# Attention with four score banks and three single maxima banks, later map differences, and one-hot rows waited for tile by tile

**Profile.** How to read it: one execution, slowest core, us unless ns; L and a number is a source line. 1 busy time by engine, 2 the same in 40 slices (tenths; PEclk the granted TensorE clock), 3 DMA queues, 4 the chain that set the end, 5 groups by cost and what they waited for, 6 DMA issues and landing times. The chain is left out here.

```text
span 6348.0 us, 93303 instructions
## 1 busy us (share of the span) xinstructions
PE 5186.0 (82%) x30112; PEld 2784.6 (44%) x30112; DVE 3292.2 (52%) x4783; ACT 2604.8 (41%) x5102; POOL 1647.3 (26%) x1516
## 2 busy tenths in 40 slices
PE   6566459999977566499969799999989999988997
PEld 3455223333334455258943233333333333344797
DVE  6511447777726611331147677767767676534111
ACT  2311206766752311122223366666656665612221
POOL 1388211111101388343310111111111111002432
PEclk9678779999988687799989799999999999989998
DMA  3377451222122277509956112211211122021598
GB/s 99 101 149 149 129 143 32 60 59 74 45 72 81 86 150 149 129 0 304 323 175 192 48 36 54 50 39 36 59 46 38 42 55 45 15 66 38 182 331 282
DMA packets 499812, 660.52 MB, mean 104 GB/s; under 512 B 143488, under 2 KB 354496, under 8 KB 494176
## 3 DMA queue, kind: packets, MB, share of 16 engines
q1 hardware_dynamic: 371136, 504.38, 25.2%
q0 software_dynamic: 128256, 150.74, 12.2%
HBM read 489.33 MB, written 164.20 MB: 103 GB/s over the span
## 5 line engine op out<-in xcount | busy, mean ns | idle before, releaser
L1671 DVE TENSOR_REDUCE ea_mx<-ea_psA 128x1 f32<-128x1024 f32 (+7 forms) x1280 | 1315.5, 1061 | 480.7 <-PE ea_psA L1536 276.3
L1653 ACT ACTIVATE ea_pr<-ea_psB 128x512 f32<-128x512 f32 (+3 forms) x2560 | 1229.0, 535 | 804.9 <-PE ea_psB L1561 392.0
L1558 PE MATMUL ea_psB<-ea_qx,ea_kx 99*128 99x512 bf16 (+3 forms) x2560 | 781.4, 354 | 29.8 <-issue 21.8
L1533 PE MATMUL ea_psA<-ea_kx,ea_qx 99*128 99x512 bf16 (+3 forms) x2560 | 725.5, 361 | 75.1 <-DMA ea_kx<-in_c_k 44.0
L1671 DVE TENSOR_REDUCE ba_mx<-ba_psA 128x1 f32<-128x1024 f32 (+7 forms) x640 | 656.4, 1061 | 243.7 <-PE ba_psA L1536 145.4
L1653 ACT ACTIVATE ba_pr<-ba_psB 128x512 f32<-128x512 f32 (+3 forms) x1280 | 610.0, 535 | 360.0 <-PE ba_psB L1561 212.9
L1573 PE MATMUL ea_psO<-ea_pr,ea_vx 128*32 128x512 f32 (+3 forms) x5120 | 610.8, 547 | 2.4 <-issue 0.4
L1558 PEld LDWEIGHTS ea_psB<-ea_qx,ea_kx 99*128 99x128 bf16 x2560 | 241.6, 98 | 519.7 <-ACT ea_pr L1653 309.0
L1533 PEld LDWEIGHTS ea_psA<-ea_kx,ea_qx 99*128 99x128 bf16 x2560 | 215.4, 99 | 471.8 <-DVE ea_mx L1671 209.1
L1533 PE MATMUL ba_psA<-ba_kx,ba_qx 108*128 108x512 bf16 (+3 forms) x1280 | 365.8, 364 | 68.0 <-DMA ba_kx<-in_c_k 49.8
L1558 PE MATMUL ba_psB<-ba_qx,ba_kx 108*128 108x512 bf16 (+3 forms) x1280 | 383.7, 351 | 13.1 <-issue 6.6
(11 more groups left out here) (528 smaller groups left out, 8290.2 us busy)
## 6 DMA issues: line engine op xcount, KB each, us to landing
de_wg<-in_L_rg SPq DMA_DIRECT2D x64, 512.0 KB
de_wu<-in_L_ru SPq DMA_DIRECT2D x64, 512.0 KB
de_wd<-in_L_rd SPq DMA_DIRECT2D x64, 512.0 KB
fe_wg<-in_L_rg SPq DMA_DIRECT2D x64, 512.0 KB
fe_wu<-in_L_ru SPq DMA_DIRECT2D x64, 512.0 KB
fe_wd<-in_L_rd SPq DMA_DIRECT2D x64, 512.0 KB
ae_w<-in_L_w SPq DMA_DIRECT2D x64, 384.0 KB
ce_w<-in_L_w SPq DMA_DIRECT2D x64, 384.0 KB
```

Of the source, the lines that this page charges most:

```text
L1533: last = nc.tensor.matmul(psA[:, slot, at:at + n], qx[0:KB, s, hh, t * P:(t + 1) * P], kx[0:KB, s, hh, k:k + n], start=True, stop=not diag)
L1558: last = nc.tensor.matmul(psB[:, slot, off:BLK], kx[0:KB, s, hh, kt * P:(kt + 1) * P], qx[0:KB, s, hh, Q * BLK + off:(Q + 1) * BLK], start ...
L1653: nc.scalar.activation(pr[:, j % 2, hh, off:BLK], psB[:, exp_slot(n, s), off:BLK], ACT.Exp).then_inc(s_exp, 1)
L1671: v.tensor_reduce(out, src, AX.X, ALU.max).then_inc(s_ar, 1)
```

**Timings so far.**

| | before |
|---|---|
| median of 3 runs, us | 6333.83 |
| profiled execution's own time, us | 6349.83 |
| its span, us | 6348.0 |
| PE busy in 4200 to 5200 us (`ea`), us | 921.11 |
| DVE busy in the same stretch, us | 703.17 |
| ACT busy in the same stretch, us | 623.50 |
| granted clock of TensorE in the same stretch | 0.97 |
| whole span, DVE `TENSOR_REDUCE` of `ea` / `ba`, us | 1315.5 / 656.4 |
| whole span, ACT exponentials of `ea` / `ba`, us | 1229.0 / 610.0 |

**Reference program.**

```python
# differential attention (layer 1); layer 0 has one map and a bias, and the same shape of work
att1 = einsum('bqhd,bkhd->bhqk', q1, k1) * scale      # causal mask, then softmax
att2 = einsum('bqhd,bkhd->bhqk', q2, k2) * scale
a1, a2 = softmax(where(causal, att1, -inf)), softmax(where(causal, att2, -inf))
y = einsum('bhqk,bkhd->bqhd', a1 - lam * a2, v)
...
# routing (layer 0): sorting of token-expert pairs, a place for each, CAP places for an expert
topk_idx, topk_w = route(x, gate_weight, e_bias)      # top 8 of 64
order = argsort(topk_idx.reshape(-1))
pos = arange(T * 8) - offsets[sorted_e]
xe = zeros((64, CAP, H)).at[sorted_e, pos].set(x[order // 8], mode='drop')
```

**Modification.** In the attention, `psB` has four banks instead of three, and `psA` three single banks instead of two double ones. Maxima are taken over at most 512 columns of one map (or 256 of two) instead of 1024 (or 512 of two), so `mx` has one part for each 512 keys, which starts at a very negative number, and a reduction over the parts takes the place of a maximum of two parts. The items of a step go from 80 to 144. The transposes of the levels come 8 score blocks after the levels instead of 4, and the first difference of the maps at unit 21 of 40 instead of 18. The releases are worked out by bank. In the routing of layer 0, the wait for a one-hot row's last use stands before each tile instead of before every fourth.

```diff
-    with dve.Fori(0, NT // TU) as i:
-        dve.wait_ge(R["s_oh_used"], i * TU)
+    def tile(t, tt, first):
+        if not first:
+            dve.wait_ge(R["s_oh_used"], t - (TU - 1))
+        own, of_tile = slice(tt * K, (tt + 1) * K), ds(t * K, K)
+        nc.vector.tensor_tensor(R["ohr"][:, own, 0:NCOL], columns_of(NCOL), over(R["cf"][:, of_tile], NCOL),
+                                ALU.is_equal).then_inc(R["s_ohr"], 1)
+        nc.vector.tensor_tensor(R["ohp"][:, own, :], columns_of(P), over(R["pf"][:, of_tile], P),
+                                ALU.is_equal).then_inc(R["s_ohp"], 1)
+
+    for tt in range(TU):
+        tile(tt, tt, True)
+    with dve.Fori(1, NT // TU) as i:
         for tt in range(TU):
...
+            tile(i * TU + tt, tt, False)
...
-        for k0 in range(0, n, 2 * BLK):
-            m = min(2 * BLK, n - k0)
-            out += [(t, k0, m, (h, h + 1)) for h in (0, 2)] if m <= BLK else [(t, k0, m, (h,)) for h in range(HV)]
+        for k0 in range(0, n, BLK):
+            m = min(BLK, n - k0)
+            out += [(t, k0, m, (h, h + 1)) for h in (0, 2)] if m <= BLK // 2 else [(t, k0, m, (h,)) for h in range(HV)]
...
-M_LATER, K_AT, C_AT = 4, 6, 18
-RING_KINDS, NRING = ("A", "M", "C"), 2
+M_LATER, K_AT, C_AT = 8, 6, 21
+RING_KINDS, NRING = ("A", "M", "C"), 3
+NEXP = 4
...
-        mx = sc.sb("mx", [P, 2, HV, KT])
-        r8 = sc.sb("r8", [P, HV, 8])
+        mx = sc.sb("mx", [P, QB, HV, KT])
+        m8, r8 = (sc.sb(n, [P, HV, 8]) for n in ("m8", "r8"))
...
-        psB = sc.ps("psB", [P, 3, BLK])
-        psA = sc.ps("psA", [P, NRING, 2 * BLK])
+        psB = sc.ps("psB", [P, NEXP, BLK])
+        psA = sc.ps("psA", [P, NRING, BLK])
...
-        def exp_slot(n, s):
+        def exp_slot(n):
 
-            return (n + s) % 3
+            return n % NEXP
...
-                    if n >= 3:
-                        pe.wait_ge(s_exp, st * NSLOT + n - 2)
-                    elif not first:
-                        pe.wait_ge(s_exp, st * NSLOT - {0: (1, 0, 0), 1: (2, 1, 0)}[s][n])
+                    if n >= NEXP or not first:
+                        pe.wait_ge(s_exp, st * NSLOT + n - (NEXP - 1))
...
-                    at, m, r = st + d, mx[:, 0, :, t0:t0 + tc], r8[:, :, 0:tc]
+                    at, m, r = st + d, m8[:, :, 0:tc], r8[:, :, 0:tc]
+                    parts = mx[:, 0:(t0 + tc) * P // BLK, :, t0:t0 + tc]
...
-                    if k:
-                        c.link(v.tensor_tensor(m, m, mx[:, 1, :, t0:t0 + tc], ALU.max))
+                    c.link(v.tensor_reduce(m, parts.rearrange("p k h t -> p h t k"), AX.X, ALU.max))
```

More of the change, by code:

```diff
@@ L449, in invert_tiles_dve @@
     columns_of = lambda n: R["iota"][:, 0:n].unsqueeze(1).broadcast_to((P, K, n))
-    with dve.Fori(0, NT // TU) as i:
-        dve.wait_ge(R["s_oh_used"], i * TU)
-        for tt in range(TU):
[L453 to L457, removed]
+    def tile(t, tt, first):
[9 more added lines that the diff above has]
+    with dve.Fori(1, NT // TU) as i:
+        for tt in range(TU):
+            tile(i * TU + tt, tt, False)
 def invert_tiles_act(nc, act, R, K, NCOL):
@@ L1345, in attention_phase @@
         s_sd, s_sm, s_rd, s_rec = ([sc.sem(f"{n}{s}") for s in range(2)] for n in ("sd", "sm", "rd", "rec"))
+        s_none = sc.sem("none")
         s_b, s_exp, s_av, s_oev, s_af, s_ar, s_c, s_L, s_mT, s_k, s_rc, s_z, s_yn = (
@@ L1355, in attention_phase @@
         NK = len(KINDS)
-        CH = (3, 4, 4)
+        CH = (4, 4, 4)
         def steps_of(eng, body):
@@ L1369, in ring_slots @@
         def ring_slots(order, s):
[L1371 to L1375, removed]
-            return out
[L1378 to L1401, removed]
@@ L1403, in exp_slot, with first_slots @@
-        def exp_slot(n, s):
-            return (n + s) % 3
+            used = lambda o: [(k, a) for k, a in o if k in RING_KINDS]
+            like = step_order(two, True, True) if len(used(order)) == NR1 else order
+            banks = {u: (n + s * NR) % NRING for n, u in enumerate(used(like))}
+            return {u: (banks[u], n) for n, u in enumerate(used(order))}
+        def first_slots():
+            used = [(k, a) for k, a in FIRST_MAXIMA if k in RING_KINDS]
+            return {u: ((n - NR0) % NRING, n) for n, u in enumerate(used)}
@@ new lines, in released @@
+        def released(order, slots, earlier, earlier_slots, st):
+            last, out = {}, {}
+            for d, o, banks in ((-1, earlier, earlier_slots), (0, order, slots)):
+                n = -sum(k == "A" for k, _ in o) if d else 0
+                for k, a in o:
+                    n += k == "A"
+                    if k not in RING_KINDS:
+                        continue
+                    bank, at = banks[(k, a)][0], st + d
+                    if d == 0 and bank in last:
+                        out[(k, a)] = last[bank]
+                    if k == "A":
+                        last[bank] = (s_ar, CUT + st * NA + n)
+                    elif k == "M":
+                        last[bank] = (s_mT, (at + a[0]) * NK + a[1] + 1)
+                    else:
+                        last[bank] = (s_yn, (at - 1) * QB + a + 1)
+            return out
@@ L1528, in maxima @@
                     t, k0, m, heads = ITEMS[i]
-                    runs = [(hh, b * BLK, k0, m) for b, hh in enumerate(heads)] if len(heads) == 2 else \
-                        [(heads[0], 0, k0, BLK), (heads[0], BLK, k0 + BLK, m - BLK)]
-                    for hh, at, k, n in runs:
+                    for hh, at, k, n in [(hh, b * (BLK // 2), k0, m) for b, hh in enumerate(heads)]:
                         diag = k + n == (t + 1) * P
@@ L1549, in scores @@
                         pe.wait_ge(s_m[max(Q - 1, 0)], 16 * HV * (st0 + st + 1))
-                    if n >= 3:
-                        pe.wait_ge(s_exp, st * NSLOT + n - 2)
-                    elif not first:
-                        pe.wait_ge(s_exp, st * NSLOT - {0: (1, 0, 0), 1: (2, 1, 0)}[s][n])
+                    if n >= NEXP or not first:
+                        pe.wait_ge(s_exp, st * NSLOT + n - (NEXP - 1))
                     r = kt - Q * (BLK // P)
                     off = P * max(r, 0)
-                    slot = exp_slot(n, s)
+                    slot = exp_slot(n)
                     last = nc.tensor.matmul(psB[:, slot, off:BLK], kx[0:KB, s, hh, kt * P:(kt + 1) * P],
@@ L1602, in body @@
                     order = step_order(two, prev, nxt)
-                    earlier = FIRST_MAXIMA if not prev else step_order(two, not isinstance(st, int), True)
-                    slots, freed = ring_slots(order, s), released(order, earlier, st)
+                    slots = ring_slots(order, s)
+                    earlier = step_order(two, True, True) if prev else FIRST_MAXIMA
+                    freed = released(order, slots, earlier, ring_slots(earlier, 1 - s) if prev else first_slots(), st)
                     pe.wait_ge(s_v[s], 16 * (use + 1))
@@ L1634, in _ @@
                         pe.wait_ge(s_yn, (steps - 1) * QB + max(Q - NRING + 1, 0))
-                        difference(Q, steps, steps % 2, (Q + NRL + 1) % NRING)
+                        difference(Q, steps, steps % 2, (Q + NRL + NR) % NRING)
             @block.scalar
@@ L1652, in body @@
                             act.wait_ge(s_b, st * NSLOT + n + 1)
-                            nc.scalar.activation(pr[:, j % 2, hh, off:BLK], psB[:, exp_slot(n, s), off:BLK],
+                            nc.scalar.activation(pr[:, j % 2, hh, off:BLK], psB[:, exp_slot(n), off:BLK],
                                                  ACT.Exp).then_inc(s_exp, 1)
@@ L1668, in maximum @@
                     dve.wait_ge(s_af, count)
-                    out = mx[:, k0 // (2 * BLK), heads[0]:heads[-1] + 1, t]
+                    out = mx[:, k0 // BLK, heads[0]:heads[-1] + 1, t]
                     src = psA[:, slot, :].rearrange("p (h k) -> p h k", h=2)[:, :, 0:m] if len(heads) == 2 else psA[:, slot, 0:m]
@@ L1707, in difference @@
                     v.tensor_copy(yo[0:YR, Q % 2, :], psA[0:YR, slot, 0:BLK]).then_inc(s_yn, 1)
+                v.memset(mx[:], NEG_BIG).then_inc(s_none, 1)
                 for k in range(1, NK):
                     v.memset(ml[k][:], 0.0)
+                dve.wait_ge(s_none, 1)
                 n = 0
@@ L1745, in _ @@
                     for Q in range(QB):
-                        difference(Q, steps, (Q + NRL + 1) % NRING, last + Q + 1)
+                        difference(Q, steps, (Q + NRL + NR) % NRING, last + Q + 1)
 def output_phase(nc, name, D, C, x, yT, wo, scale, norm):
```

**Estimate beforehand.** The prediction took TensorE's fixed order, which keeps meeting full banks, to set the attention's pace, with no engine saturated. Its terms, 75 + 40 + 145 - 25 = 235 us less, gave 6100 us, range 5950 to 6250.

**After the run.** Faster: a run takes 2.7% less time than it did.

The kernel after takes 6170.18 us (median of 4 runs, 6165.95 to 6178.6) against 6335.05 us of the kernel before in the same comparison: 165 us less, a ratio of 0.9725 (95% interval 0.9703 to 0.9747).

A forecast was written before the change was run, and what follows sets the result against it.

The forecast's parts named there:

- Four score banks take much of the wait for exponentials: Attention, TensorE's weight loads of the scores: a fourth bank saves about 6 us a step over 24 steps, some 145 us.
- 25 us given back: Attention maxima: extra reductions, mostly absorbed, and a shorter ring cost 1 us a step, about 25 us.
- The price of a shorter ring: Maxima's banks in the attention: 1536 columns against 2048, so waits of the maxima's loads grow; within the 25 us loss.
- The price of the smaller reductions: VectorE in the attention: each extra reduction costs about 160 ns, 64 more a step make 10 us, mostly absorbed by waiting.
- The later difference: Second attention: asking three units later removes most of TensorE's stall for GpSimd's scaling, some 75 us over 16 steps.
- The one-hot loops: Routing: loops idle 22.6 and 22.5 us; with a wait per tile VectorE should run on, saving about 40 us.
- VectorE as the limit: Attention: 10 us a step fully exposed adds 240 us against 115 saved, about 6460 us; slower by over 0.5%: chance 0.08.

**Why the prediction was right in direction and range, and wrong in its parts.**

The time came out 165 us below the kernel before, within the range of 5950 to 6250 us; the forecast was 235 us below. The largest term, 145 us for a fourth score bank, was wrong in its mechanism and measured 9 us, and the division of the maxima, counted as a loss of 25 us, gained about 76. That the total still fell into the range is in good part luck: the two errors, 136 us too much and some 100 us too little, offset each other.

**The measured gain has two main causes of like size.** One is that TensorE asks three units later for the maps that GpSimd scales (a step has 40 units of four score blocks). With the first difference put back to unit 18 in the kernel after, TensorE waits 37.5 us in eight steps for GpSimd again, and the kernel takes 6234 us, 64 us more. The other is the division of the maxima into single banks of 512 columns. With both changes of order (later differences, later transposes of the levels) and nothing else the kernel took 6279 us; with the single banks and the waits for each one-hot tile as well, and still three score banks, 6179 us. Of these 100 us the traces give 24 to the one-hot loops, which were not run alone; that leaves about 76. Step lengths of these two kernels (122.6 and 117.4 us in the second attention, 112.0 and 110.3 in the first) make it 97 us over both attentions, so this part is not known closer than some 75 to 100 us. The fourth score bank adds 9 us, which the intervals do not tell from nothing. Along this way the parts are 61 (both changes of order), 76, 24 and 9, 170 us in all against 165 measured in another comparison.

Part of either cause may be TensorE's clock. Over eight steps of the second attention the granted clock was 0.96 of full speed in the kernel before, 0.97 with the new order alone, 0.98 with the single banks on three score banks and in the kernel after, and 0.96 again with the first difference put back. No run separated this. An estimate from above: were all of TensorE's 908 us of busy time in these steps stretched by the 0.02, that would be some 18 us of the 65 us by which the eight steps became shorter.

**The step that failed: "Four score banks take much of the wait for exponentials", 145 us.** The wait of the scores' weight loads for ScalarE's exponentials did fall, from 146 us in eight steps to 64, but it fell to 72 us with three score banks as before, and stayed at 154 us with the new order alone on the old banks. So the number of score banks was not what made TensorE wait there; the fourth is worth 0.4 us a step where 6 were counted. What changed between those two runs is the size of the maxima's blocks and, with it, TensorE's order: of the 160 score blocks of a step of the second attention, 57 followed another one with nothing between them before (56 with the new order alone), and 14 do now, as one sees by counting in the programs' orders. ScalarE gets its scores spread out rather than in twos and threes. Whether the spreading or the earlier release of half a slot gives the 76 us was not told apart, and the waits do not add up to it: while this one fell, that of the maxima's weight loads for VectorE rose by more (from 123 to 221 us between the same two runs), and the step still became shorter.

**The maxima: 25 us given back, where 76 were gained.** The price of a shorter ring was sized rightly: with a fourth maxima bank in place of the fourth score bank, so that the ring has its 2048 columns again, the kernel takes 6150 us, 29 us less than with three banks for either. What the forecast put at nothing is the gain of dividing the blocks. With three score banks and 2048 columns in the ring the kernel took 6279 us with double banks and 6150 with single ones, 129 us less, some 105 without the part of the one-hot loops. The wait of the maxima's weight loads for VectorE did grow, as was forecast, from 90 to 223 us in eight steps. The price of the smaller reductions was too high: 160 ns for each extra one was taken from the difference of two mean durations. In the second attention 1024 more reductions raised VectorE's busy time by 62.4 us, 61 ns each, or 3.9 us a step and not 10. The durations of neighbouring instructions overlap: 1280 times 1061 ns is 1358 us, where the busy time is 1315.5, and 2304 times 654 ns is 1507, where it is 1377.9.

**The later difference: 75 us forecast, 48 and 64 measured.** The stall was sized rightly, since the wait for GpSimd fell from 90.3 to 18.4 us in the whole phase. With the later difference alone on the old banks the kernel took 48 us less; in the kernel after, the difference is worth 64 us. By the step lengths of the second attention the two are 68 and 79 us, so the runs do not show the term to be wrong by more than their own spread. What the forecast did not see is that the stall had kept the levels' small operations out of GpSimd's 4.5 us pass. Without it VectorE was held in that pass, and on the old banks the transposes waited 43 us in eight steps. Delaying the transposes moved this wait to the maxima and brought 10 us, which the intervals do not tell from nothing; what the collision costs was not measured.

**The one-hot loops: 40 us forecast, 24 measured.** Of the idle time of 22.6 us with seven waits in a routing, nearly all was counted as gain. But one of the seven waits took 14.3 us, and the other six 1.4 us each. One wait of 10.9 us remains, with the wait now made for each tile: TensorE's first product of these rows starts 22.5 us after the first of VectorE's one-hot operations (`ohp`, 177.3 against 154.8 us). Only the rest belonged to the batch of four.

**VectorE as the limit**, named as the way to a slower kernel, did not come: it is busy 751 of 940 us in eight steps and waits 158 us for the maxima's scores.

**What to carry to other kernels.**

A wait for a full buffer need not ask for another buffer: with the maxima's blocks halved and put between the score blocks, the wait for the exponentials halved, and a further bank was then worth 9 us there but 29 us in the maxima's ring. Before a stall is removed, see what else runs while it lasts: here it kept VectorE's small operations clear of GpSimd's pass. The cost of an extra instruction is read from the busy time of a group, not from the difference of its mean durations, and a total over several waits should be opened before it is counted as gain: here one of seven waits made up 14.3 of 22.6 us, and most of it stayed.

**What the runs showed of the hardware.**

A small VectorE operation on SBUF can stand until GpSimd's operation on SBUF ends, while reductions are not seen to. In one step of the kernel after (start us, duration us):

```profile
4847.25 4.51 POOL L1513 TENSOR_TENSOR ea_rec<-ea_osb,ea_rec 128x2048 f32<-128x2048 f32 x1 [35.89 <-DMA ea_rec<-sums]
...
4847.71 4.09 DVE L1687 TENSOR_SCALAR ea_ml<-ea_m 128x16 bf16<-128x16 f32 x1
...
4851.83 0.17 DVE L1688 SCALAR_TENSOR_TENSOR ea_r<-ea_m,ea_ml 128x16 f32<-128x16 f32 x1
```

The operation on 16 columns, 0.18 us by its median, took 4.09 us and ended at 4851.80, where GpSimd ended at 4851.76. The maxima from PSUM have a longest duration of 694 ns over the whole phase, though some run inside the pass, and the reduction over the parts, which reads SBUF, one of 275 ns. The Trainium skill states this in "SBUF — State Buffer", section "SBUF: two separate sides": VectorE and GpSimd share a pair of ports, which a VectorE instruction needs if it runs in a two-port mode or has two inputs in SBUF (against a GpSimd instruction that reads SBUF, as this one does); the pair is a lock and not a split of bandwidth, and the loser waits for the whole instruction. These rows agree. That GpSimd's pass lies in the same 4.5 us as the levels is an effect of the later difference: with the first difference put back to unit 18 and all else as in the kernel after, no operation of the levels in the second attention took over 0.36 us.
